# Small heads' cross attention: value products in three batches per group, maxima in two-bank steps of two heads, two score banks

### What is the reference?

```python
cq = heads(ci @ cq_w, NH, CHD)            # NH = 16, CHD = 8
ckv = encoder_outputs @ ckv_w             # (4, 1601, 128) @ (128, 256)
ck, cv = jnp.split(ckv, 2, axis=-1)
ck, cv = (heads(ck, NH, CHD), heads(cv, NH, CHD))
cctx = sdpa(cq, ck, cv, causal=False)     # softmax(q k^T / sqrt(8)) v
cctx = cctx.transpose(0, 2, 1, 3).reshape(b, l, CC)
hidden_states = hidden_states + cctx @ cdense_w
```

### What was edited?

The maximum pass of a group is cut into 7 steps in place of 13 parts: six of two heads by 512 keys, written by two matmuls into a pair of banks (`X[t % 2]`) and reduced by one VectorE instruction over 128x1024, and one of the last 66 columns of four heads as before. The steps of the next group are issued at tiles 0, 1, 3, 4, 6, 7 and 9 of a group, two of them ahead of the loop for the second group. All banks of `x` belong to the maximum pass, so the scores alternate between two banks, and a score matmul waits for the exp of two tiles before in place of three. The value products run in three batches per group: tiles 0 to 3 after the scores of tile 4, tiles 4 to 7 after those of tile 8, and tiles 8 to 12 after the scores of tile 1 of the next group, or at the end. The copy of a finished group's output moves from tile 1 to tile 2, and the transpose of the maxima from ahead of the scores of tile 12 to behind those of tile 11.

```diff
--- before.py
+++ after.py
@@ -67,8 +67,9 @@
 WARM = {1: 12, 4: 12, 5: 12}
 VXW = 16
 HEADW = S2 - 3 * 512 + 1
-CPARTS = 13
-LEAD = 5
+CSTEPS = 7
+STEP_AT = (0, 1, 3, 4, 6, 7, 9)
+CROSS_PV = {1: (-5, 0), 4: (0, 4), 8: (4, 8)}
 MAX_AT = {5: (0,), 6: (1, 2), 7: (3,), 8: (4, 5), 9: (6,), 10: (7,)}
 
 def constants(half):
@@ -345,7 +346,7 @@
         ck_mm, kn_read, kn_low, cv_mm, cv_read = sig("ck_mm", 4), sig("kn_read", 4), sig("kn_low", 4), sig("cv_mm", 4), sig("cv_read", 4)
         vx_init, qb_init, cq_mm, cq_read = sig("vx_init", 6), sig("qb_init", 3), sig("cq_mm"), sig("cq_read")
         ks_mm, ks_read, qg_mm, qg_read = sig("ks_mm", 8), sig("ks_read", 8), sig("qg_mm"), sig("qg_read", primed=True)
-        mc2_mm, mc2_read, nmc, nmc_t, sc_set = sig("maxc_mm", 4 * CPARTS), sig("maxc_read", 4 * CPARTS), sig("nmc"), sig("nmc_t"), sig("sc_set", primed=True)
+        mc2_mm, mc2_read, nmc, nmc_t, sc_set = sig("maxc_mm", 4 * CSTEPS), sig("maxc_read", 4 * CSTEPS), sig("nmc"), sig("nmc_t"), sig("sc_set", primed=True)
         sc_mm, pc_exp, pvc_mm = sig("sc_mm", 4 * KT), sig("pc_exp", 4 * KT, primed=True), sig("pvc_mm", 4 * KT, primed=True)
         cc_read, cc_sum, cc_ready, cd_mm = sig("cc_read"), sig("cc_sum", 2), sig("cc_ready", 2), sig("cd_mm")
 
@@ -396,17 +397,9 @@
 
             return (PV, X[1][:, 512:1024])[half]
 
-        def half_bank(k):
-
-            return X[k // 2][:, k % 2 * 512:k % 2 * 512 + 512]
-
-        def max_bank(g):
-
-            return half_bank(g % 3)
-
-        def st_bank(n):
-
-            return (ST[0][:], ST[1][:], half_bank(3))[n % 3]
+        def max_step(t):
+
+            return t // CSTEPS, t % CSTEPS, X[t % 2]
 
         def slot(n):
 
@@ -857,8 +850,8 @@
                         cross_shifts(gr + 1)
                     act.wait_ge(sc_mm.handle, sc_mm.at(0, n + 1))
                     act.wait_ge(pvc_mm.handle, pvc_mm.at(0, max(0, n - 7)))
-                    act.activation(slot(n), st_bank(n), ACT.Exp, scale=float(HC2) ** -0.5).then_inc(pc_exp.handle, 1)
-                    if gr and k == 1:
+                    act.activation(slot(n), ST[n % 2][:], ACT.Exp, scale=float(HC2) ** -0.5).then_inc(pc_exp.handle, 1)
+                    if gr and k == 2:
                         cross_out(gr - 1)
                     if gr < 2 and k == 5:
                         cross_queries(gr + 2)
@@ -1363,22 +1356,21 @@
                 mm(MI[:, 0:P], cr[:, r + 2], cqh[:], True, False)
                 mm(MI[:, 0:P], cr[:, r + 3], cql[:], False, True).then_inc(qg_mm.handle, 1)
 
-            def cross_max(g):
-
-                if g >= 4 * CPARTS:
-                    return
-                gr, m, bank = g // CPARTS, g % CPARTS, max_bank(g)
-                h, c = m // 3, m % 3
-                if m == 0:
+            def cross_max(t):
+
+                gr, step, bank = max_step(t)
+                if step == 0:
                     pe.wait_ge(qg_read.handle, qg_read.at(gr))
-                if g >= 3:
-                    pe.wait_ge(mc2_read.handle, mc2_read.at(0, g - 2))
-                if m < 12:
-                    t = mm(bank, qb2[gr % 3][:, h], ks2[gr][:, c * 512:(c + 1) * 512])
+                if t >= 2:
+                    pe.wait_ge(mc2_read.handle, mc2_read.at(0, t - 1))
+                if step < 6:
+                    c = slice(step // 2 * 512, step // 2 * 512 + 512)
+                    for n in range(2):
+                        m = mm(bank[:, n * 512:(n + 1) * 512], qb2[gr % 3][:, step % 2 * 2 + n], ks2[gr][:, c])
                 else:
                     for h in range(4):
-                        t = mm(bank[:, h * HEADW:(h + 1) * HEADW], qb2[gr % 3][:, h], ks2[gr][:, 1536:1536 + HEADW])
-                t.then_inc(mc2_mm.handle, 1)
+                        m = mm(bank[:, h * HEADW:(h + 1) * HEADW], qb2[gr % 3][:, h], ks2[gr][:, 1536:1536 + HEADW])
+                m.then_inc(mc2_mm.handle, 1)
 
             def cross_shifts(gr):
 
@@ -1398,30 +1390,34 @@
                 m.then_inc(pvc_mm.handle, 1)
 
             cross_queries(0)
-            for g in range(CPARTS + LEAD):
-                if g == 4:
-                    cross_queries(1)
-                cross_max(g)
-                if g == CPARTS + 1:
-                    cross_shifts(0)
+            cross_max(0)
+            cross_max(1)
+            cross_queries(1)
+            for t in range(2, CSTEPS):
+                cross_max(t)
+            cross_max(CSTEPS)
+            cross_shifts(0)
+            cross_max(CSTEPS + 1)
             for n in range(4 * KT):
                 gr, kt = n // KT, n % KT
                 if kt == 0:
                     pe.wait_ge(sc_set.handle, sc_set.at(gr))
-                if kt == 12 and gr < 3:
-                    cross_shifts(gr + 1)
-                pe.wait_ge(pc_exp.handle, pc_exp.at(0, max(0, n - 2)))
-                mm(st_bank(n), ks2[gr][:, kt * P:(kt + 1) * P], qb2[gr % 3][:].rearrange("p h n -> p (h n)")).then_inc(sc_mm.handle, 1)
-                cross_max(CPARTS + LEAD + n)
+                pe.wait_ge(pc_exp.handle, pc_exp.at(0, max(0, n - 1)))
+                mm(ST[n % 2][:], ks2[gr][:, kt * P:(kt + 1) * P], qb2[gr % 3][:].rearrange("p h n -> p (h n)")).then_inc(sc_mm.handle, 1)
+                if kt in STEP_AT and gr < 3 and (gr or kt >= STEP_AT[2]):
+                    cross_max(CSTEPS * (gr + 1) + STEP_AT.index(kt))
                 if gr < 2 and kt == 4:
                     cross_queries(gr + 2)
+                if kt == 11 and gr < 3:
+                    cross_shifts(gr + 1)
                 if gr == 3 and kt == 6:
                     pe.wait_ge(cc_read.handle, cc_read.at(2))
                     mm(X[0][:, 0:3 * P], cc[:, C_SELC], cx[:, 0:3].rearrange("p k n -> p (k n)")).then_inc(cc_sum.handle, 1)
-                if n >= 2:
-                    cross_pv(n - 2)
-            cross_pv(4 * KT - 2)
-            cross_pv(4 * KT - 1)
+                if kt in CROSS_PV and n > 1:
+                    for v in range(*CROSS_PV[kt]):
+                        cross_pv(KT * gr + v)
+            for v in range(8, KT):
+                cross_pv(3 * KT + v)
             pe.wait_ge(cc_read.handle, cc_read.at(3))
             mm(X[1][:, 0:P], cc[:, C_SELC], cx[:, 3]).then_inc(cc_sum.handle, 1)
             for last in range(2):
@@ -1814,16 +1810,17 @@
             tt(cql[:], MI[:, 0:P], r32(cqh[:]), ALU.subtract).then_inc(cq_read.handle, 1)
             def cross_max(gr):
 
-                for m in range(CPARTS):
-                    g = CPARTS * gr + m
-                    h, c, bank = m // 3, m % 3, max_bank(g)
-                    dve.wait_ge(mc2_mm.handle, mc2_mm.at(0, g + 1))
-                    if m < 12:
-                        t = dve.tensor_reduce(mxc[:, h, c:c + 1], bank, AX.X, ALU.max)
+                for step in range(CSTEPS):
+                    t = CSTEPS * gr + step
+                    bank = max_step(t)[2]
+                    dve.wait_ge(mc2_mm.handle, mc2_mm.at(0, t + 1))
+                    if step < 6:
+                        j, c = step % 2, step // 2
+                        m = dve.tensor_reduce(mxc[:, 2 * j:2 * j + 2, c], bank[:].rearrange("p (h n) -> p h n", h=2), AX.X, ALU.max)
                     else:
-                        t = dve.tensor_reduce(mxc[:, :, 3], bank[:, 0:4 * HEADW].rearrange("p (h n) -> p h n", h=4), AX.X, ALU.max)
-                    t.then_inc(mc2_read.handle, 1)
-                dve.wait_ge(mc2_read.handle, mc2_read.at(0, CPARTS * (gr + 1)))
+                        m = dve.tensor_reduce(mxc[:, :, 3], bank[:, 0:4 * HEADW].rearrange("p (h n) -> p h n", h=4), AX.X, ALU.max)
+                    m.then_inc(mc2_read.handle, 1)
+                dve.wait_ge(mc2_read.handle, mc2_read.at(0, CSTEPS * (gr + 1)))
                 if gr:
                     dve.wait_ge(nmc_t.handle, nmc_t.at(gr - 1))
                 dve.tensor_reduce(nmx[:, 0], mxc[:], AX.X, ALU.max, negate=True).then_inc(nmc.handle, 1)
```

### Where does the old version spend its time?

One profiled execution on the slowest core, in us unless ns is written; L12 is line 12 of the kernel. 1 busy time (PEld: TensorE's weight loads), 2 busy tenths in 40 slices (PEclk: granted clock), 3 DMA queues, 4 the chain that ended last, 5 costly groups with the idle time before them and its releaser, 6 DMA issues.

```text
span 484.8 us, 6981 instructions; the slowest of 8 cores (481.2 to 484.8 us)
## 1 busy us (share of the span) xinstructions
PE 436.4 (90%) x2730; PEld 316.9 (65%) x2730; DVE 261.1 (54%) x404; ACT 218.5 (45%) x403; POOL 163.1 (34%) x154
## 2 busy tenths in 40 slices
PE   2689999999999999989895999999879999989793
PEld 2577676767676666656683979888645454459592
DVE  3866586857686677842405235335558555234313
ACT  2738575757575756444011245226123666721110
POOL 2898657574848384933400021201000000000000
PEclk9789999999999999999988788888866888999769
DMA  8951000000000510040650000000090000000000
GB/s 216 280 127 30 2 18 0 28 0 18 2 16 1 176 58 1 1 174 1 192 165 1 0 1 0 1 1 1 0 366 25 1 1 0 1 2 2 0 1 11
DMA packets 5937, 23.34 MB, mean 48 GB/s; under 512 B 1040, under 2 KB 3088, under 8 KB 4752
## 3 DMA queue, kind: packets, MB, share of 16 engines
q1 hardware_dynamic: 5904, 22.89, 15.1%
HBM read 22.76 MB, written 0.13 MB: 47 GB/s over the span
## 4 chain that ended last, share of the span: by engine, by line
PE 82%; DVE 10%; ACT 3%; DMA 2%; issue 1%; POOL 1%; SPq 1%; ACTq 0%; POOLq 0%; DVEq 0%
PE x L880 26%; PE st L880 24%; PE pv L880 23%; PE mi L880 7%; DMA mask_ints<-in_mask 2%; DVE max_cross L1822 1%; DVE prob_sums L1798 1%; DVE max_parts L1698 1%; PE x L1003 1%; POOL rstd_work L558 1%; DVE recip_sum L1718 1%; ACT cq_blocks L842 1%; DVE bn_stats L1614 0%; DVE k_hi_lo L1472 0%; DVE max_parts L1525 0%
## 5 line engine op out<-in xcount | busy, mean ns | idle before, releaser
L573 POOL TENSOR_TENSOR prob_sums<-prob_sums,probs 128x512 f32<-128x512 f32 x68 | 87.2, 1282 | 19.4 <-ACT probs L701 14.1
L701 ACT ACTIVATE probs<-st 128x512 f32<-128x512 f32 x104 | 60.5, 597 | 54.8 <-PE st L880 50.5
L1525 DVE TENSOR_REDUCE max_parts<-x 128x1 f32<-128x832 f32 x64 | 64.0, 1022 | 27.3 <-PE x L880 27.0
L880 PE MATMUL pv<-probs,v 128*64 128x256 f32 x416 | 64.3, 401 | 1.4 <-DVE recip_sum L1632 1.4
L880 PE MATMUL st<-q_hi_hi,k_hi_lo 128*128 128x256 f32 x208 | 62.7, 326 | 1.1 <-ACT sin_t L678 1.0
L880 PEld LDWEIGHTS st<-q_hi_hi,k_hi_lo 128*128 128x128 f32 x208 | 39.1, 188 | 35.7 <-issue 26.2
L558 POOL TENSOR_TENSOR rstd_work<-rstd_work 128x2 f32<-128x2 f32 x6 | 4.2, 696 | 162.0 <-DVE rstd_work L1469 162.0
L880 PE MATMUL st<-q_lo_shift,k_hi_rows 128*128 128x256 f32 x208 | 53.5, 281 | 0.0
L1822 DVE TENSOR_REDUCE max_cross<-x 128x1 f32<-128x512 f32 x48 | 31.8, 689 | 17.8 <-PE x L880 17.7
L880 PEld LDWEIGHTS st<-q_lo_shift,k_hi_rows 128*128 128x128 f32 x208 | 39.3, 189 | 0.0
L880 PEld LDWEIGHTS pv<-probs,v 128*64 128x64 f32 x416 | 22.0, 135 | 23.2 <-issue 10.4
(11 more groups left out here) (282 smaller groups left out, 893.7 us busy)
## 6 DMA issues: line engine op xcount, KB each, us to landing
w_gate_up<-in_wgu SPq DMA_DIRECT2D x1, 3072.0 KB, 10.8
const_r_raw<-in_const_r SPq DMA_DIRECT2D x1, 2432.0 KB, 12.9
w_ff<-in_w SPq DMA_DIRECT2D x2, 1024.0 KB, 6.5
w_qk<-in_wqk SPq DMA_DIRECT2D x1, 2048.0 KB, 10.3
w_pair<-in_w SPq DMA_DIRECT2D x8, 192.0 KB, 2.5
w_down<-in_wdn SPq DMA_DIRECT2D x1, 1536.0 KB, 14.5
w_o<-in_wo SPq DMA_DIRECT2D x1, 1024.0 KB, 5.3
w_gate<-in_wg SPq DMA_DIRECT2D x1, 1024.0 KB, 9.4
```

The costliest lines, as they stand in the source:

```text
L573: pool.tensor_tensor(acc[:, 0], acc[:, 0], prob[:, kt % 4], ALU.add).then_inc(prob_added.handle, 1)
L701: act.activation(prob[:, kt % 4], ST[kt % 2][:], ACT.Exp, scale=HD0 ** -0.5).then_inc(p_exp.handle, 1)
L880: return pe.matmul(out, lhsT, rhs, start=start, stop=stop, skip_group_check=True)
L1525: dve.tensor_reduce(mxs[:, qt, h, half:half + 1], X[n % 2][:].rearrange("p (c n) -> p c n", c=2)[:, :, 0:QUART], AX.XY, ALU.max).then_inc( ...
```

### How fast was the old version?

| what | before |
|---|---|
| time, median of 2 runs | 485.84 us (485.03 to 486.64) |
| the profiled execution's own time | 486.57 us |
| its span on the slowest core (core 3) | 484.8 us |
| spans of the 8 cores | 481.2 to 484.8 us |
| TensorE busy | 436.4 us (90%) |
| VectorE, ScalarE, GpSimd busy | 261.1, 218.5, 163.1 us |
| 384 to 396 us: TensorE, VectorE, ScalarE busy; granted clock | 11.75, 6.59, 8.46 of 12 us; 0.81 |
| 410 to 426.6 us: the same | 15.72, 3.72, 12.20 of 16.6 us; 0.99 |

### What happened to the run time?

Slower: a run takes 0.66% more time than it did.

| | before | after the change |
|---|---|---|
| median of the runs | 486.7 us | 490.0 us |
| ratio, 95% interval | | 1.0066 (1.0048 to 1.0083) |
| span of the profiled execution, slowest core | 484.8 us | 487.1 us |
| TensorE busy in it | 436.4 us | 431.3 us |
| VectorE, ScalarE busy | 261.1, 218.5 us | 258.1, 216.5 us |

The kernel is 0.7% slower, although TensorE is busy for less time.

A forecast was written before the change was run, and what follows sets the result against it. The matrix engine was taken to bound the small-head cross attention. Savings of 6.3 us in three groups, 0.6 in the last and 0.3 in the maximum pass sum to 7.2 us, 478.6; predicted 478.5 us, range 474 to 483.5.

The forecast's parts named there:

- A switch between 32-column and 128-column weights: Small-head cross attention: 0.2 to 0.25 us there and back; ten fewer switches save 2.0 to 2.5 us per group.
- Exp starves while a batch runs: First three groups: with two score banks exp stalls during four or five value products, 0.3 us added per group.
- TensorE's sum and ScalarE's sum: Per group after the change: about 12.6 us of matrix engine work against some 10.5 us of exp and copies.
- The strongest way to the other side: Two banks lock exp and scores, each batch starves exp 1.3 us: group 15.5 us, last 11.5, total 489 us.
- The last group saves 0.6 us: Last group, without maximum: about 0.62 us per tile, 8.1 us, plus 1.2 starving and 0.3 tail, against 10.2.
- The maximum pass of the first group saves 0.3 us: Maximum pass alone: 12 reduces in 7.3 us become six of about 1.15 with one more matmul ahead.

### Why was the prediction wrong?

It forecast 478.5 us from 485.84, 1.5% faster; the measured change is 0.7% slower, 490.0 against 486.7 us. The main cause is that the change leaves TensorE waiting: the time that the batches free is taken back by two score banks, 4.4 us of it, and by the two-bank maximum steps, 2.0 us. The chain of kernels shows it: 486.1 us before, 483.7 with batches alone, 488.0 with batches and two score banks, 490.0 with the whole change. By the mean spans of cores at the same granted clock it is 483.0, 479.7, 484.2 and 486.3 us near 0.89 and 470.3, 463.3, 467.8 and 472.5 near 0.95, where the two-bank steps thus cost more, 4.7 us. In 26 us of the main loop TensorE had 3.9 us without work, where it had 0.5. With the waits its clock is lower, and seven throwaway matmuls at the start of the stage show what that is worth: they took the changed kernel from 477.4 to 473.5 us, the level of the kernel before on that chip (473.9).

The stage of the change on core 6, from the first maximum matmul to the last value product, in the same four kernels: the kernel before, batches alone, batches with two score banks, the whole change. The columns are the stretch, its length, busy us of TensorE's matmuls, its weight loads, VectorE, ScalarE and GpSimd, the granted clock, DMA share and GB/s.

```profile
360.60:427.10 66.50, 64.80 (x544) 32.10 (x544) 36.98 (x58) 40.02 (x84) 0.00 (x0) 0.83 0.12 40
```

```profile
362.50:423.00 60.50, 56.01 (x544) 38.25 (x544) 35.20 (x58) 36.98 (x83) 0.00 (x0) 0.78 0.13 45
```

```profile
360.70:424.90 64.20, 57.59 (x544) 36.67 (x544) 35.89 (x58) 38.29 (x83) 0.00 (x0) 0.81 0.13 39
```

```profile
361.10:428.60 67.50, 58.74 (x544) 37.61 (x544) 33.80 (x34) 38.01 (x83) 0.00 (x0) 0.80 0.10 31
```

The batches take 8.8 us of busy time from TensorE and give 2.8 us of waits; two score banks add 2.1 us of waits and 1.6 of busy time, the two-bank steps 2.2 and 1.2. By the mean of all eight cores the whole change leaves TensorE 5.4 us less busy in the stage and 6.2 us longer without work, so that the stage is only 0.8 us longer than before (67.3 against 66.5). A further 1.6 us, of 2.8 us that the cores' spans grew by, arise behind the stage, in code that no kernel here changes (57.8 against 56.2 us to the end), where the clock was at 1.2 GHz for 17.6 us in place of 14.2.

- *A switch between 32-column and 128-column weights costs 0.2 to 0.25 us there and back; ten fewer save 2.0 to 2.5 us a group.* Right. On the kernel before, the value products of a tile took 0.41 us between scores. Four tiles of them took 1.19 us in a batch, 0.30 each. With batches alone a group of 13 tiles took 13.6 us in place of 15.6 at the same granted clock, 0.81. The Trainium skill, TensorEngine Tiling (Array Packing), section Key Properties, says that a change of tiling mode drains the engine, and that agrees with the trace.
- *Exp starves while a batch runs, for 0.3 us a group that count.* This is the step that failed. It allowed 0.3 us for the waits of two banks and batches together. With two banks in place of three the second group took 13.9 us in place of 12.4 at the clock's full level, 1.5 us more. On cores with the lower clock it took 16.0 in place of 13.6: in each of the four a drop to 1.2 GHz now fell into this group and its mean granted clock was 0.75 in place of 0.81. The prediction held TensorE's sum and ScalarE's sum side by side, 12.6 and 10.5 us, and took the larger. With two banks neither can run ahead: a batch of 1.2 to 1.5 us leaves exp idle for 1.1 us and more (1.80 in the second group), and then the 1.47 us query copy leaves TensorE idle for 1.04 (with three banks 0.34), so that parts of both sums add up. Two score banks without batches cost 0.5 us, within the spread of the runs: it is the meeting of the two that costs. (The sum also had a slip: 14.9 less 12.6 less 0.3 is 2.0 and not 2.1 a group, 0.3 us in all.)
- *The strongest way to the other side that it named, exp and scores in lock step at 15.5 us a group and 489 us in all.* In kind it came true: exp starves behind each batch and scores then wait for exp. That its numbers came near too, 15.6 us for the second group on core 6 and 490.0 in all, is partly luck. Its 15.5 stood against the 14.9 us that the prediction took for a group before, but the second group took 15.6 us before as well, and the first three groups together took 44.4 us against 44.1 before, on the mean of the cores. Its 11.5 us for the last group came on two cores only (12.1), where the clock dropped to 1.2 GHz in it; the others took 10.9.
- *The last group saves 0.6 us.* Near. It lost its switches and runs exp at 0.57 us a tile between batches, with gaps of 0.8 to 1.1 us at them; from its first exp to its last value product it took 10.9 us on six cores, against 11.4 before.
- *The maximum pass of the first group saves 0.3 us.* Wrong in sign: from its first matmul to the first exp it took 12.3 us on five cores in place of 11.1 to 11.4; on three it took 11.4. One step took 1.27 us in place of the 1.15 forecast. Two reductions in a row do start 1.14 apart, but two bank pairs let VectorE and TensorE wait for each other after each two: at 1.2 GHz matmuls start 0.43 us apart, 0.85 for the two of a step. The first exp came later, and the first tiles had no maxima between their scores.
- *Left out altogether: the clock.* The prediction took the durations at the granted clock of before. After the change TensorE stayed at 1.2 GHz for the first 15 to 18 us of the stage on five of the eight cores, before for at most 12 us. Over the whole stage it was there for 17.4 us on the mean of the cores, before for 9.4. Two score banks did not add to this (13.3 us with batches alone, 10.6 with both, on the cores at the lower clock); the two-bank steps did. With the throwaway matmuls in, it fell from 21.3 to 8.4 us, the mean clock over the first 16 us was 0.81 in place of 0.50, and the stage took 62.3 us in place of 65.6. The Trainium skill, TensorE: Matmul & The Clock Gate, section A second HAM failure mode: psum-queue depth-cycling, tells of this: short idle times between groups of matmuls, as an engine cycles through PSUM banks, are enough to let its clock swing between half and full, and that costs throughput. The throwaway matmuls agree with it.

The 4.4 us of two banks are split only in part. On core 6 the stage grew by 3.7 us, 2.1 of it TensorE's idle time; the other 1.6 are longer busy time, though the clock was not at 1.2 GHz for longer. By the second group it is where the drops fall, but that is argued and not shown. The last 2.0 us hold the two-bank steps, their places in the loop and the moved transpose of the maxima together. No kernel had both batches, three banks and the two-bank steps, as the banks don't suffice.

### What carries over to other kernels?

Regroup work by kind only as far as the buffers between the engines reach: before a batch, count the banks that the consumer has to live on while it runs. Here two banks fed exp for 1.2 us and the batch, with the maxima ahead of it, took longer. A bank that is worth nothing to an even order can be worth 1% to a bursty one, so price a bank together with the order that uses it. Where TensorE gains time only to wait, read the granted clock of the stretch too; filling short waits with throwaway matmuls is a cheap test, and here paid 0.8%. Compare the changed stage and the unchanged rest apart.

### What did the runs show of the hardware?

The part behind the cross attention, which no kernel here changes, took from 54 to 59 us, mostly by how long the clock stayed at its half level in it: on core 5 of the kernel before 54.4 us with 9.1 at 1.2 GHz, on core 0 of the change 59.3 with 19.5. Three windows from the last value product to the end, the kernel before on core 6, the change on core 0 and the batches alone on core 6, each a fence:

```profile
427.00:483.00 56.00, 42.36 (x259) 37.69 (x255) 19.43 (x52) 7.66 (x16) 1.38 (x2) 0.86 0.01 3
```

```profile
427.70:486.70 59.00, 45.11 (x255) 40.78 (x255) 19.43 (x52) 7.66 (x16) 1.38 (x2) 0.83 0.01 3
```

```profile
423.00:482.00 59.00, 45.12 (x255) 40.78 (x255) 19.42 (x52) 7.65 (x16) 1.37 (x2) 0.84 0.01 3
```

VectorE and ScalarE did the same in the same time; only TensorE took 2.7 us longer. This is a large part of why batches alone gave only 2.5 us in all. On core 6 they made the stage 6 us shorter (60.5 us in place of 66.5) and the part behind it 3 us longer (59.0 in place of 56.0); over the cores at that clock it is 60.3 in place of 66.5 and 58.9 in place of 56.2. On the cores near 0.95 they gave 7.0 us in all. That a gain in the middle of a kernel shifts what follows against the clock's changes is a guess from this, and no run here shows how to steer it.

The granted clock of 0.81 is a level of its own and no mean of the other two: each stretch of 3 us between 375 and 408 us of the kernel before, on core 3, shows 0.81. It is not granted by the die. With batches alone (spans and mean clock of the whole execution by core), cores 0, 1, 6 and 7 had it for a part of the execution and the other two pairs at no time, 15 us apart:

```profile
core 0: 479.9 us, clock 0.891
...
core 2: 463.3 us, clock 0.950
...
core 4: 465.8 us, clock 0.942
...
core 6: 482.0 us, clock 0.887
```

The Trainium skill, TensorE: Matmul & The Clock Gate, section Seeing it yourself, ascribes a clock of 13/16 to a current limiter that takes the whole die; the 13/16 agrees with the 0.81 of the windows, the whole die does not: cores 0 to 3 are one die, and two of them had it.
